# Mamba block on one core: zero products in the head, the second norm's statistics moved ahead, and the last pair's order changed

**Profile.** The page is one execution under the profiler, slowest core; times in us unless marked ns, Lnnn a source line. Parts: engine busy times, 40 slices in busy tenths (PEclk is TensorE's granted clock), DMA queues, the critical chain, the costliest instruction groups (busy, mean ns, idle before and its releaser), DMA issues.

```text
span 381.2 us, 7211 instructions
## 1 busy us (share of the span) xinstructions
PE 335.1 (88%) x2752; PEld 193.8 (51%) x2752; DVE 279.8 (73%) x547; ACT 235.7 (62%) x393; POOL 117.9 (31%) x124
## 2 busy tenths in 40 slices
PE   3459998999899998999899989999899989989652
PEld 1124664465554755466455654475446554565310
DVE  3645678849787887778796987788786978575652
ACT  1034676675866686775866686586766587675621
POOL 3400257014530346015610355023700364033400
PEclk9859999999999999999999999999999999998966
DMA  8973122410260224212060225113131224020211
GB/s 278 193 180 95 41 58 52 118 33 12 57 168 14 86 57 94 73 39 88 31 167 14 86 57 124 57 28 113 32 82 29 70 58 110 15 84 2 57 56 56
DMA packets 24946, 29.19 MB, mean 77 GB/s; under 512 B 19024, under 2 KB 19024, under 8 KB 24912
## 3 DMA queue, kind: packets, MB, share of 16 engines
q1 hardware_dynamic: 24912, 28.73, 28.9%
HBM read 8.67 MB, written 4.19 MB: 34 GB/s over the span
## 4 chain that ended last, share of the span: by engine, by line
PE 73%; DVE 12%; ACT 9%; issue 2%; POOL 2%; DMA 1%; DVEq 0%; POOLq 0%
PE bb L1007 8%; PE fa L971 8%; PE fa L972 7%; PE ba L1096 6%; PE fa L936 4%; PE fa L930 4%; DVE gmat L601 4%; PE ba L1104 4%; PE fa L961 4%; PE ba L1115 3%; PE bb L1070 3%; DVE stats L408 3%; PE fa L953 2%; PE bb L953 2%; ACT td L816 2%
## 5 line engine op out<-in xcount | busy, mean ns | idle before, releaser
L368 POOL TENSOR_TENSOR gmat<-gmat,cbs 128x512 f32<-128x512 f32 x32 | 40.6, 1270 | 39.2 <-ACT gmat L810 39.2
L601 DVE TENSOR_TENSOR gmat<-bb,cbs 128x512 f32<-128x512 f32 x64 | 42.1, 681 | 9.7 <-ACT bb L810 9.4
L1096 PE MATMUL ba<-gmat,xdt 128*32 128x128 f32 x1024 | 40.2, 280 | 7.1 <-POOL gmat L368 3.7
L328 POOL TENSOR_TENSOR gs<-gs,mhalf 128x1 f32<-128x1 f32 x16 | 8.8, 548 | 105.4 <-DVE gs L419 105.4
L810 ACT ACTIVATE bb<-bb 128x512 f32<-128x512 f32 x64 | 34.9, 574 | 6.2 <-PE bb L1070 6.2
L1096 PEld LDWEIGHTS ba<-gmat,xdt 128*32 128x32 f32 x1024 | 25.0, 110 | 23.9 <-issue 23.9
L971 PE MATMUL fa<-uu,conv_w 128*128 128x512 f32 x64 | 34.1, 614 | 0.0
L1007 PEld LDWEIGHTS bb<-ct,xbc 128*128 128x128 f32 x256 | 30.4, 192 | 5.4 <-issue 5.2
L972 PE MATMUL fa<-uu,conv_w 128*128 128x512 f32 x64 | 32.6, 591 | 0.0
L1007 PE MATMUL bb<-ct,xbc 128*128 128x128 f32 x256 | 31.7, 277 | 0.0
L781 ACT ACTIVATE xbc<-fa,wgt 128x512 f32<-128x512 f32 x32 | 21.8, 682 | 14.7 <-PE fa L972 14.2
(11 more groups left out here) (141 smaller groups left out, 714.7 us busy)
## 6 DMA issues: line engine op xcount, KB each, us to landing
uu<-u SPq DMA_DIRECT2D x32, 256.0 KB, 4.3
x_in<-in_x SPq DMA_DIRECT2D x8, 512.0 KB, 5.4
ystack<-mlp SPq DMA_DIRECT2D x16, 256.0 KB, 3.7
out<-res SPq DMA_DIRECT2D x8, 512.0 KB, 2.8
rrow<-in_rrows SPq DMA_DIRECT2D x4, 512.0 KB, 8.4
ct<-xbc SPq DMA_DIRECT2D x16, 128.0 KB, 2.3
lrow<-in_lrows SPq DMA_DIRECT2D x2, 512.0 KB, 10.1
wgt<-in_weight SPq DMA_DIRECT2D x1, 803.5 KB, 7.0
```

The source lines that it names most:

```text
L368: nc.gpsimd.tensor_tensor(gmat[v % GMATS][:, :, :], gmat[v % GMATS][:, :, :], cbs[:, b, i, :].unsqueeze(1).to_broadcast([P, HEADS, CHUNK]) ...
L601: nc.vector.tensor_tensor(gmat[v % GMATS][:, :, :], diff_banks[v % 4].rearrange("p (h i) -> p h i", h=HEADS), cbs[:, b, i, :].unsqueeze(1) ...
L1096: last = mm(ba[r:r + 2 * HDIM, s, j * CHUNK:(j + 1) * CHUNK], xdt[:, b, i, pair, odd * 2 * HDIM:(odd + 1) * 2 * HDIM], gmat[(2 * i + b) % ...
```

**Old kernel.**

| of the profiled execution | before |
|---|---|
| its own time | 382.98 us |
| span of the profile | 381.2 us |
| TensorE matmul busy | 335.1 us (88%) |
| VectorE busy | 279.8 us (73%) |
| ScalarE busy | 235.7 us (62%) |
| GpSimd busy | 117.9 us (31%) |
| chain that ended last, by engine | PE 73%, DVE 12%, ACT 9%, issue 2%, POOL 2% |
| TensorE granted clock, 10 to 15, 20 to 25, 25 to 30 us | 0.75, 0.50, 0.54 of full |
| TensorE busy, 130 to 175 us (one step) | 43.29 of 45 us |
| TensorE busy, 0 to 25 us | 9.08 of 25 us |
| granted clock, 340 to 350, 350 to 360, 360 to 370, 370 to 382 us | 0.83, 1.00, 0.71, 0.64 |

**Reference program.**

```python
x = x + dct2d(group_norm(x))                 # 32 groups; DCT over rows and columns
u = tokens(group_norm(x))                    # (16, 1024, 64)
z0, x0, z, xBC, dt = split(u @ in_proj_w.T)
dt = softplus(dt + dt_bias)
xs, B, C = split(silu(causal_conv4(xBC) + conv_b))
h[t] = h[t-1] * exp(dt[t] * A) + dt[t] * xs[t] * B[t]     # 4 heads, state 32
y = (h[t] . C[t] + D * xs) * silu(z)
y = y * rsqrt(mean(y * y) + 1e-5) * norm_w
out = concat(silu(z0) * x0, y) @ out_proj_w.T
s = sigmoid(relu(mean_tokens(out) @ se_w1.T + se_b1) @ se_w2.T + se_b2)
x = x + out * s
```

**Patch.** TensorE gets products of zeros (`keep_busy`) into a bank that is not otherwise used then: three before it waits for the constants, and one, five and two between the products of the head. GpSimd clears the tile of zeros first for that. In each step VectorE does the second norm's statistics before units 2 and 3, splits the readout of the state in two, and ScalarE, GpSimd and TensorE take their parts of that norm and of the projection of dt earlier. In the last pair, one out product of pair 6 stands before the readout of the scan, ScalarE's sum and VectorE's gated output of pair 6 come after the last units, in a tile of their own (`x_in[0]`), and both squares come after all chunks.

```diff
--- before.py
+++ after.py
...
+
+        def out_of(n):
+
+            return x_in[0] if n == PAIRS - 2 else o
...
+            nc.gpsimd.memset(st_dec[:, :, :], 0.0).then_inc(res_free[1], 16)
             nc.gpsimd.memset(rms_eps[:, :], RMS_EPS)
             nc.gpsimd.memset(mhalf[:, :], -0.5).then_inc(res_free[0], 16)
-            nc.gpsimd.memset(st_dec[:, :, :], 0.0).then_inc(res_free[1], 16)
...
+                norm(n + 1, 1)
                 main(n, 7)
                 direct_add(n, 0)
-                norm(n + 1, 1)
...
+            def state_y(n, s):
+
+                skip = (1 - s) * CHUNK
+                cols = slice(s * HALF + skip, (s + 1) * HALF)
+                dve.wait_ge(e_ready, 2 * n + s + 1)
+                dve.wait_ge(yi_done, 2 * n + s + 1)
+                nc.vector.tensor_tensor(e_ch[:, cols], ba[:, s, skip:], e_ch[:, cols], ALU.mult)\
+                    .then_inc(t1_ready, 1)
...
-                state_y(n)
+                state_y(n, 0)
+                norm2_stats(m)
+                main(n, range(2, 4))
                 if later(n):
                     out_relu(n - 1)
-                main(n, range(2, 5))
-                norm2_stats(m)
-                main(n, range(5, 7))
+                state_y(n, 1)
+                main(n, range(4, 6))
                 norm_var(m, 1)
-                main(n, range(7, 9))
+                main(n, range(6, 8))
                 norm_shift(m, 1)
-                main(n, range(9, 16))
+                main(n, range(8, 16))
...
-            main(PAIRS - 1, range(2, 8))
+            state_y(PAIRS - 1, 0)
+            state_y(PAIRS - 1, 1)
+            main(PAIRS - 1, range(2, 13))
+            gated_y(PAIRS - 1, 1, 0)
+            main(PAIRS - 1, range(13, 16))
             out_mean(PAIRS - 2)
-            main(PAIRS - 1, range(8, 10))
+            gated_y(PAIRS - 1, 1, 1)
             out_relu(PAIRS - 2)
-            main(PAIRS - 1, range(10, 11))
-            gated_y(PAIRS - 1, 1, 0)
-            main(PAIRS - 1, range(11, 14))
-            out_gated(PAIRS - 2, 0, PAIRS // 2 - 1)
-            main(PAIRS - 1, range(14, 16))
-            gated_y(PAIRS - 1, 1, 1)
             y_norm(PAIRS - 1, 0)
             y_norm(PAIRS - 1, 1)
+            out_gated(PAIRS - 2, 0, PAIRS // 2 - 1)
             out(PAIRS - 1, 1, PAIRS // 2 - 1)
...
-                main(n, range(6, 12))
+                main(n, range(6, 10))
                 norm2(m)
-                main(n, range(12, 16))
...
-            main(PAIRS - 1, range(2, 8))
+            main(PAIRS - 1, range(2, 16))
+            y_square(PAIRS - 1, 0)
             out_sum(PAIRS - 2)
-            main(PAIRS - 1, range(8, 12))
-            y_square(PAIRS - 1, 0)
-            out_exp(PAIRS - 2)
-            main(PAIRS - 1, range(12, 16))
             y_rms(PAIRS - 1, 0)
             y_square(PAIRS - 1, 1)
             y_rms(PAIRS - 1, 1)
+            out_exp(PAIRS - 2)
             out_sum(PAIRS - 1)
             out_exp(PAIRS - 1)
...
-            pe.wait_ge(const_loaded, 16)
             mm = nc.tensor.matmul
+
+            def keep_busy(times):
+
+                zeros = st_dec[:, :, :].rearrange("p a k -> p (a k)")
+                for _ in range(times):
+                    mm(ba[:, 0, 0:CH * LINKS], zeros[:, 0:P], zeros, start=True, stop=True)
...
-            def out_product(n, p):
+            def out_product(n, s):
                 if n == PAIRS - 2:
                     pe.wait_ge(se_exp, n)
                     pe.wait_ge(xbt1_ready, n + 2)
-                pe.wait_ge(mlp_loaded, 32 * n + 32)
-                for s in range(2):
-                    pe.wait_ge(yn_ready, 4 * n + 2 * s + 2)
-                    for b in range(2):
-                        r = slice(b * CH, (b + 1) * CH)
-                        last = mm(out_bank(n, s)[r, :], out_w[:, r], ystack[b][:, s * HALF:(s + 1) * HALF],
-                                  start=True, stop=True)
-                    last.then_inc(o_done, 1)
+                if s == 0:
+                    pe.wait_ge(mlp_loaded, 32 * n + 32)
+                pe.wait_ge(yn_ready, 4 * n + 2 * s + 2)
+                for b in range(2):
+                    r = slice(b * CH, (b + 1) * CH)
+                    last = mm(out_bank(n, s)[r, :], out_w[:, r], ystack[b][:, s * HALF:(s + 1) * HALF],
+                              start=True, stop=True)
+                last.then_inc(o_done, 1)
...
                 if later(n):
-                    out_product(n - 1, 1 - p)
+                    out_product(n - 1, 0)
+                    out_product(n - 1, 1)
...
-                main(n, range(3, 6))
+                main(n, range(3, 5))
                 project_dt(m)
+                main(n, range(5, 6))
                 project_mlp(m, 0)
                 main(n, range(6, 8))
                 project_mlp(m, 1)
                 project_z(m)
                 sums(m)
 
+            pe.wait_ge(res_free[1], 16)
+            keep_busy(3)
+            pe.wait_ge(const_loaded, 16)
             dct1(0)
             norm1(0)
+            keep_busy(1)
             dct2(0)
+            keep_busy(5)
             norm2(0)
+            keep_busy(2)
...
+            out_product(PAIRS - 2, 0)
...
             main(PAIRS - 1, range(0, 2))
-            out_product(PAIRS - 2, 0)
-            main(PAIRS - 1, range(2, 5))
+            out_product(PAIRS - 2, 1)
+            main(PAIRS - 1, range(2, 8))
+            y_squares(PAIRS - 1, 0)
             out_gates1(PAIRS - 2)
-            main(PAIRS - 1, range(5, 6))
+            y_squares(PAIRS - 1, 1)
             out_gates2(PAIRS - 2)
-            y_squares(PAIRS - 1, 0)
-            main(PAIRS - 1, range(6, 8))
-            y_squares(PAIRS - 1, 1)
+            out_product(PAIRS - 1, 0)
             out_product(PAIRS - 1, 1)
```

More of the change, by code:

```diff
@@ L578, in state @@
                                              0.0, ALU.mult, ALU.add).then_inc(st_ready, 1)
-            def state_y(n):
-                dve.wait_ge(e_ready, 2 * n + 2)
-                for s in range(2):
[L584 to L588, removed]
+            def state_y(n, s):
[5 more added lines that the diff above has]
+                    .then_inc(t1_ready, 1)
             def main(n, units):
@@ L641, in out_gated @@
                 dve.wait_ge(res_free[p], 16 * k + 16)
-                nc.vector.scalar_tensor_tensor(res[p][:, :], o[:, :], se[:, 4:5], x1[n % 3][:, :], ALU.mult, ALU.add)\
+                nc.vector.scalar_tensor_tensor(res[p][:, :], out_of(n)[:, :], se[:, 4:5], x1[n % 3][:, :], ALU.mult, ALU.add)\
                     .then_inc(res_ready, 1)
@@ L719, in _ @@
             main(PAIRS - 1, range(0, 2))
-            state_y(PAIRS - 1)
-            main(PAIRS - 1, range(2, 8))
+            state_y(PAIRS - 1, 0)
[3 more added lines that the diff above has]
+            main(PAIRS - 1, range(13, 16))
             out_mean(PAIRS - 2)
-            main(PAIRS - 1, range(8, 10))
+            gated_y(PAIRS - 1, 1, 1)
             out_relu(PAIRS - 2)
-            main(PAIRS - 1, range(10, 11))
-            gated_y(PAIRS - 1, 1, 0)
-            main(PAIRS - 1, range(11, 14))
-            out_gated(PAIRS - 2, 0, PAIRS // 2 - 1)
-            main(PAIRS - 1, range(14, 16))
-            gated_y(PAIRS - 1, 1, 1)
             y_norm(PAIRS - 1, 0)
             y_norm(PAIRS - 1, 1)
+            out_gated(PAIRS - 2, 0, PAIRS // 2 - 1)
             out(PAIRS - 1, 1, PAIRS // 2 - 1)
@@ L833, in out_sum @@
                     act.wait_ge(o_done, 2 * n + s + 1)
-                    nc.scalar.activation(o[:, s * HALF:(s + 1) * HALF], out_bank(n, s), ACT.Identity,
+                    nc.scalar.activation(out_of(n)[:, s * HALF:(s + 1) * HALF], out_bank(n, s), ACT.Identity,
                                          accum_out=osum[:, s:s + 1]).then_inc(o_ready, 1)
@@ L862, in step @@
                     out_exp(n - 1)
-                main(n, range(6, 12))
+                main(n, range(6, 10))
                 norm2(m)
-                main(n, range(12, 16))
+                main(n, range(10, 16))
                 gates_exp(m)
```

**Forecast.** The prediction bounded head, steps and tail differently: TensorE's half-speed clock and DMA queues, waits for VectorE's gmat, and last-pair waits. 384.2 - 4 - 3 - 5 = 372 us; it predicted 372.5 us, between 367.5 and 378.5.

**After the run.** New time over old: 1.0178, so slower.

The changed kernel takes 389.66 us (median of four runs, 389.11 to 389.86), the kernel before 383.83 us on the same chip: ratio 1.0178, 95% interval [1.0137, 1.022]. It is slower by 1.8%; 372.5 us was forecast. The profiled execution took 389.84 us, with a span of 388.1 us (381.2 us before).

What follows compares the result with a forecast made beforehand.

Steps and rivals of the forecast that it cites:

- Steps: forecast 3 us faster: Seven steps: second norm's statistics moved ahead partly fill VectorE's wait for the scan's readout; 0.4 us a step, 3 us.
- Head: forecast 4 us earlier: Head: zero products hold the clock and shorten DCT products and projections; full DMA queues limit step 0's gain to 4 us.
- Tail: forecast 5 us: Last pair: out product fills the scan wait, readout may keep full clock, pair 6's gated output hides behind last out product; 5 us.
- The way to slower that was told: Low head clock costs 3 us, later relu and unit 4 0.5 us a step, tail gains nothing: 391 us; chance 0.02.

**Why the prediction was wrong.**

**The main cause.** A step is one pair's scan with the next pair's norms and projections; its sixteen units of decays are multiplied on VectorE and GpSimd and used two at a time by TensorE's eight chunks of products. In each step the two small products of the second norm stood on TensorE behind chunk 2, while VectorE had the norm's variance ahead of unit 6. VectorE stood 1.74 us for that product with unit 6 ready, GpSimd had the next link, the power of the variance, ahead of unit 7, TensorE stood 1.1 and 0.8 us behind VectorE in a middle step, and then its granted clock fell to 0.50, which is 1.2 GHz, in six of seven steps. With the two products moved ahead of chunk 2, and the rest of the change kept, the kernel took 372.07 us instead of 389.66 us (0.9735 instead of 1.0178 of the time of the kernel before), and the seven steps 287.9 us instead of 304.8 us (291.5 us before the change). With the steps in their old order and the rest changed it took 378.37 us.

**Two costs in one hole.** With the hole filled by products that nobody uses the kernel took 381.14 us and its steps 296.3 us. These products lasted no longer than the waits: the chunk behind them starts 14.3 us behind the scan with and without them, and 13.2 us behind it with the norm's products moved. So 8.5 us of the 16.9 us are the clock and 8.4 us are the wait itself, 1.2 us a step each. The Trainium skill, page "TensorE: Matmul & The Clock Gate", section "What's actually happening", says that "the default state is throttled, and activity releases the throttle." The traces agree: 0.50 behind such holes (in a middle step TensorE was busy for 1.1 of 3 us there), 1.00 throughout the steps when they were filled. In one step of seven, though, the clock held behind the same holes; why is not shown.

**Steps: forecast 3 us faster, measured 13.3 us slower.** The step that failed is the gain of 0.4 us a step for moving the second norm's statistics ahead ("I count 0.4 us a step, 3 us"); measured was a loss of 1.9 us a step. It priced only the later unit 4 and the later relu. It took the 0.8 us that TensorE waits in each step as removed together with the statistics. It did not follow the norm's chain onward through the other engines' orders: the statistics came early, but TensorE's norm products kept their place behind chunk 2, while VectorE's and GpSimd's use of them went ahead of units 6 and 7. A gain of the forecast's size was there to be had: with the products in the right place a middle step is 0.5 us shorter than before (41.6 against 42.1 us). That the kernel then took 372.07 us, next to the 372.5 us forecast, is in part luck: its head began the first scan 1.1 us earlier and not 4, and its tail gave 7.5 us and not 5.

**Head: forecast 4 us earlier, measured 1.3 us later at the first scan.** The forecast was that zero products hold the clock while TensorE waits for VectorE, and that full DMA queues still let step 0 start 4 us earlier. That was right in kind. The DCT products took 2.22 and 1.98 us instead of 3.46 and 3.68 us, the shifted copies of u were issued 1.4 to 3.2 us earlier, and TensorE waited for them to land. But the first product of step 0 came at 32.34 us instead of 33.47, so the term was mis-sized: 1.1 us instead of 4. In six profiled executions with this head it came between 30.7 and 34.1 us, so the size of this term is uncertain by more than a microsecond. The clock fell in the wait for the copies, 4.0 us, and the low clock took 2.5 us: with that wait filled by five products of zeros it was 15.9 us from the first product to the scan, against 18.4 us. The whole kernel gained nothing from that (390.15 us), as the clock then fell sooner in step 0. The forecast had no term for the wait that an early head makes itself.

**Tail: forecast 5 us, measured 7.8 us.** Right in direction, and larger than forecast. No run put the tail back alone, so how the gain divides is read from the profiles and not tested; in the six other profiles of kernels with this tail the tail took 32.1 to 33.3 us, against 40.3 us before. The readout of the scan took 1.94 us instead of 3.26 us, at the full clock, and the gated output of pair 6 (2.30 us between the last units before) stood behind the last norm at 1.28 us. TensorE's longest wait for the last units was 1.26 us instead of 2.50 us.

**The side.** The chance of 0.02 for slower by over 1% was far too low. The way to slower that was told came to 391 us, close to the 389.66 us measured, but only by luck: it had 3 us lost to a low clock in the head, 3.5 us in the steps and no gain in the tail, where 1.3 and 13.3 us were lost and 7.8 us won. It had the clock in the wrong place. From about 6 us to 28 us the zero products held it, and it fell in the wait for the copies and in the steps, where the profile before showed 1.00 and TensorE busy for 43.29 of 45 us. The new order's longer waits could not be seen in that profile; they followed from reading all four engines' orders against each other.

**What to carry to other kernels.**

When an operation moves ahead on one engine, every link of its chain has to move on the other engines too: check for each wait which other work stands ready behind it, and whether the product that ends it stands ahead of work that it need not follow. A hole in TensorE's work can cost more than its length: here the clock behind the holes cost as much as the wait. So read the granted clock by stretches of 1 or 2 us and not only the busy share. Filling the hole with unused products is a quick test of what the clock costs; moving the right two instructions was worth twice as much.

**What the runs showed of the hardware.**

- Products of zeros hold TensorE's clock like others: with eleven of them in the head the profile shows a granted clock of 1.00 up to 30 us, where it shows 0.50 to 0.84 in parts of it before.
- The clock column does not fit the durations in the first microseconds. It shows 1.00 from the start, but the first three zero products (six records) took 4.85 us and five later ones (ten records) 3.92 us, so the first three ran at half speed. In the kernel before the first DCT product took 3.46 us where the column shows 1.00, and 1.88 us later.
- Two holes of 1.1 and 0.8 us, close together, came before 3 us or more at 0.50 in six steps of seven; in the seventh, with the same orders, the clock held. With VectorE's variance behind unit 6 there was one hole of 2.0 us, and the clock fell in all seven. Waits of 0.4, 0.8 and 0.4 us within 6 us, as in a middle step before, never did it, nor did one of 0.75 us with the norm's products moved.
- The length of a hole alone does not tell whether the clock falls: a wait of 1.4 us in step 0 left it at 1.00 in the changed kernel and in that with the norm's products moved, and came before ten us at 0.50 with five more products of zeros ahead of step 0.
- Those five kept the clock up at the start of step 0 (1.02 us for a pair of matmuls instead of 2.05), and yet the whole took 390.15 us: the clock fell some 6 us earlier in step 0.
- The copies of u were issued 1.4 to 3.2 us earlier than before, and step 0's first product came only 1.1 us earlier. Over the six profiles with this head it came between 30.7 and 34.1 us.
